# Down projection as one float32 matmul on unsplit operands instead of three matmuls on high and low halves

## What was changed

The copy hh, the difference hl, and the split of the down weights (wd_h, wd_l) are removed. One matmul of type float32 reads the weights as loaded and h as VectorE wrote it. VectorE's multiply gets a wait for the down matmul four blocks back, since TensorE now reads its buffer. Gate and up keep their three matmuls.

```diff
-        wd_h, wd_l = sb("wd_h", [P, BLOCKS, P], F32R), sb("wd_l", [P, BLOCKS, P], F32R)
...
-        hh, hl = (sb(n, [P, BUFS, TOK], F32R) for n in ("hh", "hl"))
...
-            def rest(i, steady, slot):
-
-                if before := block_of(i, steady, slot - 1):
-                    _, _, b, n, w, _ = before
-                    act.wait_ge(s_h, n + 1)
-                    if not isinstance(n, int) or n >= REUSE:
-                        act.wait_ge(s_d, n - REUSE + 1)
-                    nc.scalar.activation(hh[0:w, b % BUFS], h32[0:w, b % BUFS], ACT.Copy).then_inc(s_hh, 1)
...
-            def down_high(u, i, steady):
-                high_half("wd", wd_h[:, 0:FULL, :], wd_s[:, 0:FULL, :], 2)
-                high_half("wd", wd_h[0:WIDTH[-1], FULL, :], wd_s[0:WIDTH[-1], FULL, :], 2)
...
-            def start(i, steady, slot):
-
-                if before := block_of(i, steady, slot - 2):
-                    _, _, b, n, w, _ = before
-                    dve.wait_ge(s_hh, n + 1)
-                    nc.vector.tensor_tensor(hl[0:w, b % BUFS], h32[0:w, b % BUFS],
-                                            hh[0:w, b % BUFS].bitcast(F32), ALU.subtract).then_inc(s_hlo, 1)
-
             def main(i, steady, slot):
 
                 if before := block_of(i, steady, slot - 1):
                     _, _, b, n, w, par = before
                     dve.wait_ge(s_u, n + 1)
                     dve.wait_ge(s_sc, n + 1)
+                    if not isinstance(n, int) or n >= BUFS:
+                        dve.wait_ge(s_d, n - BUFS + 1)
                     nc.vector.tensor_tensor(h32[0:w, b % BUFS], pu[par][0:w, :], sc[0:w, b % BUFS],
                                             ALU.mult).then_inc(s_h, 1)
...
-            def down_low(u, i, steady):
...
             def down(s, u, b, n, w, par):
 
-                pe.wait_ge(s_hlo, n + 1)
+                pe.wait_ge(s_h, n + 1)
...
                 if isinstance(n, int) and n == 0:
-                    pe.wait_ge(s_wlo["wd"], 2)
-                h, l = hh[0:w, b % BUFS], hl[0:w, b % BUFS]
-                nc.tensor.matmul(py[:], wd_h[0:w, b, :], h, start=b == 0, stop=False)
-                nc.tensor.matmul(py[:], wd_h[0:w, b, :], l, start=False, stop=False)
-                nc.tensor.matmul(py[:], wd_l[0:w, b, :], h, start=False, stop=b == BLOCKS - 1).then_inc(s_d, 1)
+                    pe.wait_ge(s_win["wd"], 32)
+                nc.tensor.matmul(py[:], wd_s[0:w, b, :], h32[0:w, b % BUFS], start=b == 0,
+                                 stop=b == BLOCKS - 1).then_inc(s_d, 1)
```

More of the change, by code:

```diff
@@ L281, in macaron @@
         s_gpc, s_sel, s_rep = sem("pool_consts"), sem("sel_ready"), sem("rep_ready")
-        split = ("rw", "wg", "wu", "wd", "wq", "wk", "wv")
-        s_win = {w: sem(f"{w}_in") for w in split[:4]}
+        split = ("rw", "wg", "wu", "wq", "wk", "wv")
+        s_win = {w: sem(f"{w}_in") for w in ("rw", "wg", "wu", "wd")}
         s_whi = {w: sem(f"{w}_hi") for w in split}
@@ L287, in macaron @@
             "low_done", "bm_ready", "bmix_done", "mixin_done", "mx_ready", "mix_done"))
-        s_g, s_sg, s_u, s_c, s_cs, s_sc, s_h, s_hh, s_hlo, s_d = (sem(n) for n in (
+        s_g, s_sg, s_u, s_c, s_cs, s_sc, s_h, s_d = (sem(n) for n in (
             "gate_ready", "silu_done", "up_ready", "spread_ready", "spread_done", "scaled_done",
-            "h_done", "h_hi", "h_lo", "down_done"))
+            "h_done", "down_done"))
         s_st6 = {s: sem(f"{s}_stats6") for s in stages}
@@ L330, in iterations, with schedule @@
             run(UNITS + 1, False)
-        def schedule(i, steady, side, start=None, main=None, rest=None, end=None):
+        def schedule(i, steady, side, main=None, end=None):
             front, middle, behind = places(i, steady)
-            once = {0: ["down", "keep"], 1: ["downlow"], 2: ["halves"], 3: ["squares", "values"], 4: ["operand"],
+            once = {0: ["keep"], 2: ["halves"], 3: ["squares", "values"], 4: ["operand"],
                     5: ["mixes"], 6: ["mixed"]}
@@ L355, in schedule @@
             for slot in range(SLOTS):
-                blocks(start, slot)
                 side_work(front.get(slot, []))
@@ L359, in schedule @@
                 side_work(middle.get(slot, []))
-                blocks(rest, slot)
                 side_work(behind.get(slot, []))
@@ L620, in values_high @@
                     nc.scalar.activation(vhl[ROWS[g], g], pv[ROWS[g], :], ACT.Copy).then_inc(s_vh, 1)
-            side = {"at.kT": keys, "at.qT": queries, "f1.keep": keep, "once.keep": keep, "once.down": down_high,
+            side = {"at.kT": keys, "at.qT": queries, "f1.keep": keep, "once.keep": keep,
                     "once.halves": at_weights, "once.operand": mix_operand, "once.mixed": mix_copy,
@@ L640, in run @@
                 else:
-                    schedule(i, steady, side, main=main, rest=rest)
+                    schedule(i, steady, side, main=main)
             iterations(act, run)
@@ L811, in low_half @@
                 nc.vector.tensor_tensor(dst, src, hi.bitcast(F32), ALU.subtract).then_inc(s_wlo[w], 1)
-            def down_low(u, i, steady):
-                low_half("wd", wd_l[:, 0:FULL, :], wd_s[:, 0:FULL, :], wd_h[:, 0:FULL, :])
-                low_half("wd", wd_l[0:WIDTH[-1], FULL, :], wd_s[0:WIDTH[-1], FULL, :], wd_h[0:WIDTH[-1], FULL, :], 2)
             def at_weights(u, i, steady):
@@ L838, in values_low @@
                                             ALU.subtract).then_inc(s_vl, 1)
-            side |= {"once.downlow": down_low, "once.halves": at_weights, "once.values": at_values,
+            side |= {"once.halves": at_weights, "once.values": at_values,
                      "at.values": values_low}
@@ L855, in run @@
                 else:
-                    schedule(i, steady, side, start=start, main=main)
+                    schedule(i, steady, side, main=main)
             iterations(dve, run)
```

## What the kernel has to compute

```python
shared = silu(x @ shared_w_gate.T) * (x @ shared_w_up.T) @ shared_w_down.T
shared = shared * sigmoid(x @ shared_gate_w.T)
rw, sel = top_k(softmax(x @ gate_w.T), 2)          # 16 experts, rw normalised
combine = zeros((N, 16)).at[arange(N)[:, None], sel].set(rw)
g, h = split(einsum('nd,edf->nef', x, w_gate_up), 2, axis=-1)
h = silu(g) * h
expert_out = einsum('nef,efd,ne->nd', h, w_down, combine)
```

## The kernel as it stood

| | before |
|---|---|
| time, median of 3 runs | 707.3 us (704.8 to 708.35) |
| span of the profiled execution | 701.0 us |
| TensorE (PE) busy | 589.9 us, 84% |
| VectorE (DVE) busy | 598.7 us, 85% |
| ScalarE (ACT) busy | 347.2 us, 50% |
| GpSimd (POOL) busy | 373.7 us, 53% |

### Profiler output for the unedited kernel

How to read it: one execution, slowest core, us unless ns; L and a number is a source line. 1 busy time by engine, 2 the same in 40 slices (tenths; PEclk the granted TensorE clock), 3 DMA queues, 4 the chain that set the end, 5 groups by cost and what they waited for, 6 DMA issues and landing times. The chain is left out here.

```text
span 701.0 us, 9032 instructions
## 1 busy us (share of the span) xinstructions
PE 589.9 (84%) x2394; PEld 417.0 (59%) x2394; DVE 598.7 (85%) x1224; ACT 347.2 (50%) x633; POOL 373.7 (53%) x299
## 2 busy tenths in 40 slices
PE   2888778987899888988899888988899888976796
PEld 1675336754666556755676556755576656632574
DVE  4677878999899998899889998899889987887874
ACT  3755214743565445754556435753556444620473
POOL 4545243556644765556644666556735655524452
PEclk9999898999999999999999999999999999988997
DMA  6000000000000000000000000000000000000000
GB/s 208 15 1 0 16 1 1 0 17 0 16 0 1 15 16 0 2 15 0 15 0 0 15 15 0 0 15 0 15 0 0 1 15 2 0 1 0 0 16 15
DMA packets 11325, 7.91 MB, mean 11 GB/s; under 512 B 704, under 2 KB 10912, under 8 KB 11296
## 3 DMA queue, kind: packets, MB, share of 16 engines
q1 hardware_dynamic: 10864, 6.80, 3.1%
q10 hardware_dynamic: 432, 0.78, 0.3%
HBM read 5.48 MB, written 2.10 MB: 11 GB/s over the span
## 5 line engine op out<-in xcount | busy, mean ns | idle before, releaser
L478 POOL TENSOR_TENSOR sc<-sg,cs 128x512 f32<-128x512 f32 x128 | 171.0, 1337 | 143.6 <-ACT cs L571 133.1
L787 DVE TENSOR_TENSOR hl<-h,hh 128x512 fp32r<-128x512 f32 (+1 forms) x176 | 156.1, 887 | 30.5 <-ACT hh L580 29.9
L580 ACT ACTIVATE hh<-h 128x512 fp32r<-128x512 f32 (+1 forms) x176 | 111.0, 631 | 128.6 <-DVE h L796 127.6
L568 ACT ACTIVATE sg<-pg 128x512 f32<-128x512 f32 (+1 forms) x176 | 105.0, 597 | 95.6 <-PE pg L866 94.5
L461 POOL TENSOR_TENSOR prod<-cum,qT 128x512 f32<-128x512 f32 x64 | 96.3, 1505 | 100.6 <-DVE cum L778 84.3
L796 DVE TENSOR_TENSOR h<-pu,sc 128x512 f32<-128x512 f32 (+1 forms) x176 | 119.6, 680 | 6.9 <-POOL sc L478 6.7
L778 DVE TENSOR_TENSOR_SCAN cum<-ones,kv 128x512 f32<-128x512 f32 x64 | 119.5, 1867 | 4.7
L988 PE MATMUL py<-hh,wd_h 128*128 128x512 f32 (+1 forms) x176 | 86.8, 493 | 29.6 <-DVE hl L787 29.6
L478 POOL TENSOR_TENSOR sc<-sg,cs_shared 128x512 f32<-128x512 f32 (+1 forms) x48 | 64.2, 1337 | 58.9 <-ACT sg L568 35.0
L968 PE MATMUL pa<-prod,mix 128*128 128x512 f32 x128 | 68.8, 627 | 16.4 <-POOL prod L461 16.3
L571 ACT ACTIVATE cs<-pc 128x512 f32<-128x512 f32 x128 | 75.9, 593 | 0.6 <-PE pc L1013 0.6
(11 more groups left out here) (146 smaller groups left out, 931.0 us busy)
## 6 DMA issues: line engine op xcount, KB each, us to landing
x_next<-in_x SPq DMA_DIRECT2D x8, 256.0 KB, 2.7
out<-x_out SPq DMA_DIRECT2D x8, 256.0 KB, 2.3
cst<-in_const SPq DMA_DIRECT2D x1, 904.0 KB, 8.2
wg_s<-in_wg SPq DMA_DIRECT2D x1, 688.0 KB, 5.0
wu_s<-in_wu ACTq DMA_DIRECT2D x1, 688.0 KB, 8.5
wd_s<-in_wd SPq DMA_DIRECT2D x1, 640.0 KB, 9.7
cst<-in_const ACTq DMA_DIRECT2D x1, 64.0 KB, 2.9
wq_s<-in_wq SPq DMA_DIRECT2D x1, 64.0 KB, 5.1
```

The source lines that it names most:

```text
L478: nc.gpsimd.tensor_tensor(sc[0:w, b % BUFS], sg[0:w, b % BUFS], spread_in(b)[0:w], ALU.mult).then_inc(s_sc, 1)
L568: nc.scalar.activation(sg[0:w, b % BUFS], pg[0:w, :], ACT.Silu).then_inc(s_sg, 1)
L580: nc.scalar.activation(hh[0:w, b % BUFS], h32[0:w, b % BUFS], ACT.Copy).then_inc(s_hh, 1)
L787: nc.vector.tensor_tensor(hl[0:w, b % BUFS], h32[0:w, b % BUFS], hh[0:w, b % BUFS].bitcast(F32), ALU.subtract).then_inc(s_hlo, 1)
```

## Expected

VectorE, 73.63 of 80 us busy, was taken to bound, TensorE waiting for it. Per 80 us, 9.7 idle less 3.4 and 2 left 4.3, or 30 us over 560; with the ends 34, so 707.3 - 34 = 673 us, range 655 to 696.

## On the chip

New time over old: 0.932, so faster.

The changed kernel takes 658.2 us (656.8 to 659.9, 4 runs) against 706.05 us (703.0 to 708.4, 4 runs) before: ratio 0.932, 95% interval 0.929 to 0.936. That is 48 us less. The forecast was 673 us in a range of 655 to 696.

A forecast was written before the change was run, and what follows sets the result against it.

The forecast's parts named there:

- VectorE no longer bounds: Steady stretch: without the hl instructions VectorE loses about 18 us per 80, falling from 73.63 to some 56 us.
- TensorE waits for VectorE, most of all for hl: First of the three down matmuls: 29.6 us of TensorE idle before it, waiting for the low half hl.
- ScalarE's 111.0 us of copies: All hh copies on ScalarE, 111.0 us, taken away by the change.
- The hold of a float32 matmul: TensorE's array: a full float32 matmul holds it 0.86 us, three split matmuls 0.69 us.
- The price of that hold, 30 us: TensorE's down matmuls: 176 x 0.17 = 30 us more, or 3.4 us per 80 us.
- The idle time to be won, 9.7 us per 80: Steady TensorE idle, 80 - 70.3 = 9.7 us; about 2 us estimated to stay.
- The ends, 4 us: Fill and drain: a few us more gained through the shorter chain from h to output and dropped weight splitting.
- The strongest way to the other side, 722 us: TensorE's waits, for GpSimd and latency chains, stay; 30 us added, less 15 for hl; slower by over 0.5%: 0.08.

## Looking back

### Why the prediction was right, and where its size was off

**The main cause.** VectorE's load set the pace before, and the change took the float32r subtract hl = h - hh, 176 instructions and 156.1 us, off it. With a subtract of that shape alone put back into the changed kernel, in its old place and with nobody reading its result, the kernel took 699.9 us against 658.2: 42 of the 48 us gained. A steady unit then took 80.6 us, against 74.3 without it. TensorE waited longer for VectorE's other results (21.5 us against 11.1 for the attention's values, 11.3 us against none for h), and no longer for GpSimd's products (10.6 us against 11.3). So the cause is the subtract on VectorE, and not that the down matmul waited for its result. Its price holds both its own time and the time in which it and GpSimd's instructions hold each other up; no run separates these, nor its amount from the delay that it puts ahead of each h.

**The forecast that VectorE no longer bounds: right.** Its busy time in 80 steady us fell from 73.63 to 58.47 us, where 56 was forecast, and TensorE's rose from 70.30 to 76.57 us.

**The reading that TensorE waits for VectorE, most of all for hl: right, but the wait is a symptom.** With both halves made and the down matmul made to wait for hl, the kernel took 701.2 us; with the same work and no such wait, 704.6 us. Taking only the wait away gained nothing.

**ScalarE's 111.0 us of copies: next to nothing, as the forecast left them out of the sum.** With the copy alone put back the kernel took 660.6 us, 2 us more with overlapping intervals. ScalarE was busy half of the span before.

**The hold of a float32 matmul (how long it keeps the array), 0.86 us against 0.69 us for three float32r: right.** It measured 0.85 us in the changed kernel. This could be read from another float32 matmul of the kernel before. The Trainium skill's page "FP8 and Floating Point Precision", section "TensorE Precision Notes", says that true FP32 makes four passes through the array. The trace comes near it without showing the passes: 0.85 / 4 = 0.21 us, where one float32r matmul takes 0.23 us.

**The price of that hold, 30 us: paid as array time, but not what it costs on the path.** A kernel with VectorE and ScalarE relieved in the same way, but three float32r matmuls on a rounded h (low half left out, high weights used twice), took 650.7 us. So with a shorter hold only 7.5 us more would have been won, a quarter of 176 x 0.17 = 30. Where the rest went can be read only from that kernel's slowest execution, 656.6 us, which shows more of the loss than the others had. There a steady unit took as long as in the changed kernel (74.8 us against 74.3), and TensorE waited longer for the norm (19.3 us against 13.5), the attention's values (17.4 against 11.1) and the routing (17.3 against 14.6). The granted clock was 0.96 in 80 steady us instead of 1.00: at half rate for 8% of the time, which loses 0.04 x 80 = 3.2 us, nearly the 3.4 to 3.7 us that the shorter hold saves. That the clock is what takes it back fits these rows but isn't shown: no run kept the clock up.

**The idle time to be won, 9.7 us per 80: too small.** It was 80 less the busy time of 70.3 us. But a matmul's record lasts 0.39 to 0.40 us where the next one can start after 0.23, so before every wait some 0.16 us of waiting counts as busy, and shorter waits are not seen at all. In TensorE's timeline of the kernel before:

```profile
266.52 0.39 PE L866 MATMUL pu<-xh_f,wu_l 128*128 128x512 f32 x1
267.56 0.66 PE L891 MATMUL pt<-cst,xn_f 128*128 128x128 f32 x4 [0.66 <-DVE xn_f L671]
```

The record of 266.52 and the next, at 267.56, start 1.04 us apart, of which 0.23 is the hold. That leaves 0.81 us of waiting, and the row shows 0.66. The sum shows in the busy time per unit: 70.30/80 x 79.75 = 70.1 us before and 76.57/80 x 74.29 = 71.1 us after, 1.0 us more, where the hold grew by 22 x 0.17 = 3.7 us. So by estimate some 2.7 us per unit had been hidden. Then there were 9.7 + 2.7 = 12.4 us to be won, 3.7 went to the longer hold, 3.2 stayed as waits (the forecast had 2), and a unit became 5.5 us shorter where the forecast had 4.3 per 80.

**The ends, 4 us: a little small, or much, by where they begin.** The forecast had 4.3 us per 80 over 560 us of steady work, 30 us, and 4 us for fill and drain. At the measured 5.5 us per 79.75 the same 560 us give 38.6 us, which leaves 5.9 of the 44.5 us between the two traces for the ends. Counted by outputs, 10.5 us came before the first one, which left at 164.3 us instead of 174.8. With the subtract alone put back it left at 173.4 us, with ScalarE's copy alone at 168.4 us, so either stands on the path of the fill, and the 10.5 us are mostly not the dropped weight splitting (two VectorE instructions, 2.8 us).

The direction and the mechanism were right; the idle time to be won was sized too small, so 48 us came where 34 were forecast. Of the 48, the subtract is 42. The other 6 go with the float32 matmul, the split weights and the hand-over through ScalarE together and weren't separated. They don't come from the steady stretch, where a unit took 80.6 us with the subtract alone put back and 79.75 us in the kernel before. With the copy and the hand-over back beside the subtract the kernel took 704.6 us against 699.9, but 701.2 us when the down matmul waited for hl as well, so how much of the 6 is the hand-over stays open.

**The strongest way to the other side, 722 us: did not happen.** That way had TensorE's waits stay, because GpSimd or latency made them, with the 30 us of the longer hold on top. The waits for GpSimd's products and for routing did stay, in part: 16.3 us before the mix matmul became 11.3, and 14.5 us before the routing transpose became 14.6.

```profile
PE py L988 <- DVE hl L787: 29.6, 43, 1.6
PE pt L891 <- DVE xn_f L671: 18.7, 9, 8.2
PE pa L968 <- POOL prod L461: 16.3, 18, 1.5
PE pv L959 <- DVE kv L774: 16.3, 16, 1.6
PE pt L913 <- DVE ch_f L747: 14.5, 9, 3.3
```

```profile
PE pt L886 <- DVE ch_f L730: 14.6, 9, 2.7
PE pt L864 <- DVE xn_f L654: 13.5, 3, 11.0
PE pa L941 <- POOL prod L457: 11.3, 18, 1.3
PE pv L932 <- DVE kv L757: 11.1, 14, 1.3
```

These are TensorE's waits (us in total, times, longest), before and after. The 29.6 us for hl are gone, and the other four fell from 65.8 to 50.5 us.

### What to carry to other kernels

Where an engine is above 90% busy in the steady stretch, price a change by what it takes off that engine, up to what the next fullest engine has left: VectorE lost 147 us here, and the time fell by 48, as TensorE filled up. Don't trust a sum of waits at one instruction: the wait stands where the shortage surfaces. Splitting an operand for cheap matmuls costs a pass over it on another engine; here one float32 matmul held TensorE about 0.17 us longer than three float32r, and a subtract of 0.66 us or more on VectorE went for it. Check also that an experiment meant to move an instruction does move it: the end of one slot and the start of the next are the same place in an engine's list. When judging how much TensorE can still take, use the distance between starts of its matmuls, since busy time counts modelled ends that reach into waits.

### What was not expected of the hardware

**Some of VectorE's instructions that read only SBUF stretch beside GpSimd's.** In the kernel before, subtracts of one shape took 0.66 to 1.77 us, median 0.68, mean 0.89, while the multiply that reads one operand from PSUM took 0.67 to 0.70. From the timeline of the kernel before:

```profile
309.97 1.70 POOL L478 TENSOR_TENSOR sc<-sg,cs_shared 128x512 f32<-128x512 f32 x1 [0.44 <-ACT sg L568]
310.54 1.68 DVE L787 TENSOR_TENSOR hl<-h,hh 128x512 fp32r<-128x512 f32 x1
311.64 1.73 POOL L461 TENSOR_TENSOR prod<-cum,qT 128x512 f32<-128x512 f32 x1
```

```profile
316.46 1.28 POOL L478 TENSOR_TENSOR sc<-sg,cs_shared 96x512 f32<-96x512 f32 x1
318.75 0.66 DVE L787 TENSOR_TENSOR hl<-h,hh 128x512 fp32r<-128x512 f32 x1
318.91 1.65 POOL L461 TENSOR_TENSOR prod<-cum,qT 128x512 f32<-128x512 f32 x1 [1.16 <-DVE cum L778]
```

The subtract issued at 310.54 ends at 312.22, 0.55 us after GpSimd's product ended at 311.67; the one issued at 318.75, when GpSimd had nothing running, took 0.66 us, and GpSimd's product issued 0.16 us after it took 1.65 us. Its cost was therefore not 176 x 0.68 = 120 us but 156. In the kernel with three float32r matmuls on a rounded h, even a cast of 8 elements per partition took 1.29 us beside GpSimd's product:

```profile
332.86 1.32 POOL L478 TENSOR_TENSOR sc<-sg,cs_shared 128x512 f32<-128x512 f32 x1 [1.29 <-ACT sg L568]
...
332.92 1.29 DVE L708 CAST idxf_f<-idx_f 128x8 f32<-128x8 uint32 x1
```

The Trainium skill's page "SBUF — State Buffer", section "SBUF: two separate sides", says that VectorE's instructions in a mode that uses two ports, or with two SBUF inputs (these only against a GpSimd instruction that reads SBUF), and GpSimd's share a port pair that one of them holds for its whole instruction while the other is blocked. The trace agrees for the subtract, which ended 0.55 us behind the GpSimd instruction that it met. GpSimd's products of the attention got shorter too, in the page before and in the one after:

```profile
L461 POOL TENSOR_TENSOR prod<-cum,qT 128x512 f32<-128x512 f32 x64 | 96.3, 1505 | 100.6 <-DVE cum L778 84.3
```

```profile
L457 POOL TENSOR_TENSOR prod<-cum,qT 128x512 f32<-128x512 f32 x64 | 81.7, 1276 | 68.2 <-DVE cum L761 58.1
```

Their mean fell from 1505 to 1276 ns, while that of its products for the experts' blocks stayed (1337 and 1332 ns) and that for the shared blocks rose (1337 and 1422 ns).

**The clock fell after a short wait.** In the kernel with three float32r matmuls on a rounded h TensorE ran at 1.2 GHz, the lower of its two levels, behind a wait of 1.99 us, with matmuls 0.43 us apart instead of 0.23. From 190 to 510 us of the changed kernel the granted clock stayed at 1.00, with recorded waits of up to 1.5 us, and in the kernel before too, with waits of up to 1.6 us. Whether the length of the wait decides isn't shown.
